# Two chained 3x3 convolution layers on one core: gates widened before the transpose, copies in thirds, the last four convolutions in another order

### Which function is being tuned?

```python
# x: 16 images, 32 channels, 32x32; all convolutions are 3x3, 32 -> 32 channels, padding 1
p = mean(x, axis=(2, 3))
rweights = softmax(sigmoid(bn(relu(bn(p @ rw1.T)) @ rw2.T)) @ rw3.T + rb3, axis=1)
w = einsum('be,eoihw->boihw', rweights, experts)          # one kernel for each image, of 16 experts
out = conv(x, w)                                          # "first" convolution
cw = sigmoid(bn(relu(bn(mean(out, axis=(2, 3)) @ ca_w1.T)) @ ca_w2.T))
out = out * cw[:, :, None, None]                          # channel gate
sp = concatenate([mean(out, axis=1), max(out, axis=1)])   # per pixel, over channels
out = out * sigmoid(bn(conv7x7(sp, sa_w)))                # spatial gate
y = out + x
z = pact(bn(conv(y, wquant(w1))), a1)                     # "second" convolution, 8-bit levels
z = pact(bn(conv(z, wquant(w2))), a2)                     # "third" convolution, 8-bit levels
return pact(requant(z, a3 / 255) + requant(y, a3 / 255), a3)
```

### Which lines change?

The gates lose the transpose, the copy, the product with `lanes` and the zeroed tile: ScalarE now writes each pixel's gate 32 times side by side (`gate_wide`), and TensorE transposes that straight into the bank of a row. The copies of the mixed kernels out of PSUM are cut finer, so that the first taps wait for fewer. The last four convolutions run second(0), third(0), second(1), third(1), and the casts to f16 are shared by three engines. The last four taps of third(1) are done for rows 0 and 1 first, then for rows 2 and 3, and the closing steps go by pairs of rows. The counts of idle products change.

```diff
-        STAGES = [(0, 0), (0, 1), (1, 0), (1, 1), (2, 0), (2, 1)]
-        EMPTIED_FIRST = {(0, 1): (0, 0), (1, 0): (0, 1), (2, 0): (1, 0), (2, 1): (1, 1)}
+        STAGES = [(0, 0), (0, 1), (1, 0), (2, 0), (1, 1), (2, 1)]
+        EMPTIED_FIRST = {(0, 1): (0, 0), (1, 0): (0, 1), (2, 0): (1, 0), (2, 1): (2, 0)}
...
         def bank(kind, u, i):
-            if kind and u:
+            if kind == 1 and u:
                 return (turn_ps[:, 0:HALF], turn_ps[:, HALF:2 * HALF], gate_ps[:, :], misc_ps[:, :])[i]
...
# GpSimd
+            def second_input(u, i):
+                pool.wait_ge(*emptied(1, u, i))
+                nc.gpsimd.tensor_copy(qa[:, 2 * u + i % 2, HALF * (i // 2):HALF * (i // 2 + 1)], levels1[:, 2 * u + i % 2, i // 2, :])\
+                  .then_inc(q_pool, 1)
+            add_x(0)
+            residual(0)
+            second_input(0, 0)
+            add_x(1)
+            residual(1)
             for u in range(UNITS):
+                if u:
+                    second_input(u, 0)
                 for r in range(Q):
                     pool.wait_ge(res_ok, Q * u + r + 1)
...
# ScalarE
+            def mixed_copies(u):
                 act.wait_ge(mix_mm, 1)
+                for b, a in ((1, 1), (1, 2), (2, 2)):
+                    for r in range(Q):
+                        src, dst = mixed_copy(u, r, b, a, a + 1)
+                        nc.scalar.activation(dst, src, ACT.Copy).then_inc(mixed_act, 1)
...
-            def gate_turned(u):
-                act.wait_ge(gturn_mm, u + 1)
-                nc.scalar.activation(gate_t[:, u, :], gate_ps[:, :], ACT.Copy).then_inc(gturned, 1)
+            def gate_widen(u, r):
+                act.wait_ge(sgate_ok, 2 * (u + 1))
+                if u:
+                    act.wait_ge(spread_mm, Q * (u - 1) + r + 1)
+                nc.scalar.activation(gate_wide[:, r, :, :], gate_px[:, r, :, :, :].rearrange("p k h s -> p (k h s)").unsqueeze(2)
+                                     .to_broadcast([P, HCHUNKS * Q, C]), ACT.Copy).then_inc(wide_ok, 1)
...
             spatial_gate(0)
+            gate_widen(0, 0)
             chan_hidden(1)
+            gate_widen(0, 1)
             chan_gate(1)
-            gate_turned(0)
+            gate_widen(0, 2)
+            gate_widen(0, 3)
...
             for i in (0, 2):
                 quantise(1, 0, i)
+            second_input(0, 2)
             halo(1)
+            quantise(2, 0, 0)
+            quantise(2, 0, 2)
+            for r in range(Q):
+                finish(0, r)
             for i in (0, 2):
                 quantise(1, 1, i)
-            quantise(2, 0, 0)
-            quantise(2, 0, 2)
-            finish(0, 0)
-            finish(0, 1)
+            second_input(1, 2)
             quantise(2, 1, 0)
+            finish(1, 0)
+            finish(1, 1)
             quantise(2, 1, 2)
-            finish(0, 2)
-            finish(0, 3)
-            for r in range(Q):
-                finish(1, r)
+            finish(1, 2)
+            finish(1, 3)
...
# VectorE
             def gates(u):
                 for r in range(Q):
                     apply_gate(u, r)
+                    if (u, r) == (0, 0):
+                        chan_gate(1)
...
                 quantise(1, u, 1)
                 quantise(1, u, 3)
-                for i in range(Q):
-                    second_input(u, i)
+                second_input(u, 1)
+                second_input(u, 3)
...
             def results(u):
-                quantise(2, u, 1)
-                in_steps(u, 0)
-                quantise(2, u, 3)
-                for r in range(Q):
-                    if r < 3:
-                        in_steps(u, r + 1)
-                    add_residual(u, r)
+                for r in (0, 2):
+                    quantise(2, u, r + 1)
+                    in_steps(u, r)
+                    in_steps(u, r + 1)
+                    add_residual(u, r)
+                    add_residual(u, r + 1)
...
-            gates(1)
             dve.wait_ge(bn_ok, 1)
             second_inputs(0)
+            gates(1)
+            results(0)
             second_inputs(1)
-            results(0)
             results(1)
...
# TensorE
-            def spread_gates(u):
+            def spread_gates(u, r):
+                pe.wait_ge(wide_ok, Q * u + r + 1)
...
-                        mm = nc.tensor.matmul(gate_bank(u, r)[quad(col), :], lanes[quad(r), col, :], gate_t[quad(r), u, :], start=True, stop=True)
+                for k in range(HCHUNKS):
+                    mm = nc.tensor.transpose(gate_bank(u, r)[:, P * k:P * (k + 1)],
+                                             gate_wide[:, r, Q * k:Q * (k + 1), :].rearrange("p q c -> p (q c)"), ident)
+                mm.then_inc(spread_mm, 1)
...
-            keep_warm(22, early)
+            keep_warm(29, early)
...
-            keep_warm(6, early)
+            keep_warm(3, early)
             for n in range(TAPS):
                 tap_products(0, 0, n)
...
-                if n == 6:
+                if n == 5:
                     turn_pixels(0, 2)
                     turn_pixels(0, 3)
...
+            keep_warm(4, gate_ps[:, :])
+            for r in range(Q):
+                spread_gates(0, r)
+                if r == 0:
+                    chan_gate(1)
+                keep_warm(1, gate_ps[:, :])
             turn_pixels(1, 0)
             turn_pixels(1, 1)
-            keep_warm(12, gate_ps[:, :])
+            keep_warm(2, gate_ps[:, :])
...
-                if n == 6:
+                if n == 5:
                     spatial_conv(1)
-            turn_gates(1)
-            keep_warm(2, turn_ps[:, 0:HALF])
-            spread_gates(1)
+            for r in range(Q):
+                spread_gates(1, r)
             pe.wait_ge(*emptied(1, 0, 0))
-            keep_warm(12, early)
+            keep_warm(4, early)
+            for n in range(TAPS):
+                tap_products(2, 0, n)
             for n in range(TAPS):
                 tap_products(1, 1, n)
-            for u in range(UNITS):
-                for n in range(TAPS):
-                    tap_products(2, u, n)
+            pe.wait_ge(*emptied(2, 0, 0))
+            keep_warm(8, early)
+            for n in range(TAPS - 4):
+                tap_products(2, 1, n)
+            for rows in ((0, 1), (2, 3)):
+                for n in range(TAPS - 4, TAPS):
+                    tap_products(2, 1, n, rows)
```

More of the change, by code:

```diff
@@ L41 @@
 NSMALL = CW2 + P
-MASK, DIAG, LANE, IDX = 0, Q, Q + OE, 2 * Q + OE
+MASK, DIAG, IDX = 0, Q, Q + OE
 NCONST = IDX + P
@@ L125, in build @@
         s_exp = sb("s_exp", [P, 2 * CHUNKS * Q])
-        s_gate = sb("s_gate", [P, UNITS, HCHUNKS, Q, C])
-        gate_t = sb("gate_t", [P, UNITS, HALF])
-        lanes = sb("lanes", [P, Q, C])
+        gate_px = sb("gate_px", [P, Q, HCHUNKS, 2, 2])
+        gate_wide = sb("gate_wide", [P, Q, HCHUNKS * Q, C])
         nsmall = sb("nsmall", [C + 1, 6])
@@ L177, in build @@
         sconv_mm, sexp_ok, sgate_ok = sem("sconv_mm"), sem("sexp_ok"), sem("sgate_ok")
-        gturn_mm, gturned, lanes_ok, szero_ok = sem("gturn_mm"), sem("gturned"), sem("lanes_ok"), sem("szero_ok")
-        spread_mm, gated = sem("spread_mm"), sem("gated")
+        wide_ok, spread_mm, gated = sem("wide_ok"), sem("spread_mm"), sem("gated")
         y_dve, y_pool, resid_ok = sem("y_dve"), sem("y_pool"), sem("resid_ok")
@@ L183, in build @@
         band_ok = sem("band_ok")
-        q_ok, ratio_ok, total_ok, res_ok = sem("q_ok"), sem("ratio_ok"), sem("total_ok"), sem("res_ok")
+        q_pool, q_act, q_dve, ratio_ok, total_ok, res_ok = sem("q_pool"), sem("q_act"), sem("q_dve"), sem("ratio_ok"), sem("total_ok"), sem("res_ok")
         dve_step, pool_step = sem("dve_step"), sem("pool_step")
@@ L197, in y_inner @@
             return y[:, u, r, W:W + HALF]
-        STAGES = [(0, 0), (0, 1), (1, 0), (1, 1), (2, 0), (2, 1)]
-        EMPTIED_FIRST = {(0, 1): (0, 0), (1, 0): (0, 1), (2, 0): (1, 0), (2, 1): (1, 1)}
+        STAGES = [(0, 0), (0, 1), (1, 0), (2, 0), (1, 1), (2, 1)]
+        EMPTIED_FIRST = {(0, 1): (0, 0), (1, 0): (0, 1), (2, 0): (1, 0), (2, 1): (2, 0)}
         def stage(kind, u):
-            return 2 * kind + u
+            return STAGES.index((kind, u))
         def gate_bank(u, r):
@@ L306, in _ @@
             step(nc.gpsimd.memset(half_neg[:, :], -0.5))
-            nc.gpsimd.memset(s_gate[:, :, :, :, :], 0.0).then_inc(szero_ok, 1)
             pool.wait_ge(par_in, 16)
@@ L313, in _, with add_x @@
             bn_constants()
-            nc.gpsimd.tensor_copy(lanes[:, :, :], const_sb[:, LANE:LANE + Q].unsqueeze(2).to_broadcast([P, Q, C])).then_inc(lanes_ok, 1)
             weight_terms()
-            for u in range(UNITS):
+            def add_x(u):
                 pool.wait_ge(xb_in[u], 16 * 4)
@@ L321, in _, with residual @@
                         nc.gpsimd.tensor_tensor(y_inner(u, r), conv[:, u, r, :], xb[:, u, r, :], ALU.add).then_inc(y_pool, 1)
+            def residual(u):
```

(72 more changed lines are left out.)

6 lines of the change are left out of this document (removed).

### What did one profiled run look like?

One profiled execution on the slowest core, in us unless ns is written; L12 is line 12 of the kernel. 1 busy time (PEld: TensorE's weight loads), 2 busy tenths in 40 slices (PEclk: granted clock), 3 DMA queues, 4 the chain that ended last, 5 costly groups with the idle time before them and its releaser, 6 DMA issues.

```text
span 108.4 us, 4348 instructions
## 1 busy us (share of the span) xinstructions
PE 84.5 (78%) x1976; PEld 48.7 (45%) x1976; DVE 56.1 (52%) x140; ACT 34.0 (31%) x77; POOL 27.6 (25%) x52
## 2 busy tenths in 40 slices
PE   5993999999989999889789999866999945660000
PEld 2331329367544556545245664223788733440000
DVE  1266345890048736744993502399401909919900
ACT  3344200870068200558040001604001305508720
POOL 4070202000000800001981000097600000432990
PEclk9999679999999999999999999999999999999555
DMA  1996224312333322100000000000000000150882
GB/s 50 390 420 247 97 80 145 99 30 84 92 103 97 99 76 62 66 0 0 0 9 6 0 6 0 6 0 0 6 0 6 6 6 0 34 172 6 234 264 77
DMA packets 4129, 8.33 MB, mean 77 GB/s; under 512 B 784, under 2 KB 1552, under 8 KB 4112
## 3 DMA queue, kind: packets, MB, share of 16 engines
q1 hardware_dynamic: 3312, 6.82, 18.7%
q0 software_dynamic: 512, 1.05, 3.1%
q10 hardware_dynamic: 288, 0.20, 0.6%
HBM read 5.96 MB, written 2.10 MB: 74 GB/s over the span
## 4 chain that ended last, share of the span: by engine, by line
PE 63%; POOL 11%; issue 7%; DMA 6%; ACT 5%; DVE 4%; SPq 1%; POOLq 0%; DVEq 0%
PE conv_ps L732 18%; PE conv_ps L744 9%; PE trio_ps L744 7%; DMA xa<-in_x 6%; POOL y L321 6%; PE conv_ps L856 5%; POOL out L330 5%; PE conv_ps L756 4%; PE trio_ps L756 4%; PE trio_ps L816 3%; PE misc_ps L829 3%; PE trio_ps L711 3%; ACT levels L407 1%; DVE conv L594 1%; PE misc_ps L744 1%
## 5 line engine op out<-in xcount | busy, mean ns | idle before, releaser
L732 PE MATMUL conv_ps<-xa,mixed 32*32 32x496 f32 (+3 forms) x576 | 19.3, 580 | 0.1
L856 PE MATMUL conv_ps<-idle 128*128 128x512 f16 x61 | 18.4, 445 | 1.2 <-DVE idle L467 1.2
L732 PEld LDWEIGHTS conv_ps<-xa,mixed 32*32 32x32 f32 x576 | 10.5, 104 | 6.4 <-issue 3.1
L330 POOL DMA_DIRECT2D out<-conv x16 | 8.3, 525 | 19.8 <-ACT conv L412 19.8
L580 DVE TENSOR_REDUCE stats<-trio_ps 128x16 f32<-128x512 f32 x16 | 9.9, 682 | 5.2 <-PE trio_ps L816 5.2
L321 POOL TENSOR_TENSOR y<-conv,xb 128x512 f32<-128x512 f32 x4 | 5.9, 1506 | 26.2 <-DVE conv L594 26.2
L744 PE MATMUL trio_ps<-y,w_int 32*32 32x496 f32 (+3 forms) x216 | 9.5, 580 | 1.9 <-POOL y L321 1.9
L744 PE MATMUL conv_ps<-y,w_int 32*32 32x496 f32 (+3 forms) x288 | 10.0, 580 | 1.0 <-POOL y L321 1.0
L856 PEld LDWEIGHTS conv_ps<-idle 128*128 128x128 f16 x61 | 6.1, 109 | 9.2 <-issue 3.5
L744 PE MATMUL misc_ps<-y,w_int 32*32 32x496 f32 (+3 forms) x72 | 9.5, 580 | 0.0
L744 PEld LDWEIGHTS trio_ps<-y,w_int 32*32 32x32 f32 x216 | 5.9, 103 | 4.3 <-POOL y L321 2.3
(11 more groups left out here) (130 smaller groups left out, 125.0 us busy)
## 6 DMA issues: line engine op xcount, KB each, us to landing
xa<-in_x SPq DMA_DIRECT2D x4, 512.0 KB, 5.4
xb<-in_x SPq DMA_DIRECT2D x8, 256.0 KB, 3.1
out<-conv SPq DMA_DIRECT2D x16, 64.0 KB, 2.0
out<-conv POOLq DMA_DIRECT2D x16, 64.0 KB, 2.1
ex<-in_experts SPq DMA_DIRECT2D x1, 576.0 KB, 7.2
band<-in_band_rows SPq DMA_DIRECT2D x1, 384.0 KB, 3.0
w_raw<-in_w_rows SPq DMA_DIRECT2D x2, 144.0 KB
w_cols<-in_w_turned SPq DMA_DIRECT2D x2, 144.0 KB
```

What stands on the lines that cost most here:

```text
L330: pool.dma_start(out_b[u, r, 1, s], conv[quad(2 + s), u, r, :]).then_inc(low_done, 16)
L732: return nc.tensor.matmul(dst, mixed[quad(row), u, a, b, s::2], src[:, rows + top:rows + low, left + b - 1:right + b - 1], start=start, st ...
L856: nc.tensor.matmul(ps, idle[:, 0:P], idle[:, :], start=True, stop=True)
```

### What were the times without the change?

| what | value |
| --- | --- |
| device time, median of 3 | 109.16 us |
| the profiled execution: its own time, its span | 110.21 us, 108.4 us |
| TensorE busy | 84.5 us, 78% of the span |
| VectorE, ScalarE, GpSimd busy | 56.1, 34.0, 27.6 us |
| TensorE's share of the chain that ended last | 63% |
| last product to the end of the span | 97.3 to 108.4 us |
| instruction queue q8 | 15 packets, 0.25 MB |

### Did it help?

The kernel now needs 5.1% less time.

| what | before | after |
| --- | --- | --- |
| device time, median | 109.62 us (4 runs) | 103.6 us (4 runs, 103.45 to 104.3) |
| ratio, 95% interval | | 0.9493 [0.9395, 0.9591] |
| the profiled execution: its own time, its span | 110.21, 108.4 us | 104.3, 102.4 us |
| TensorE busy | 84.5 us (78%) | 86.1 us (84%) |
| VectorE, ScalarE, GpSimd busy | 56.1, 34.0, 27.6 us | 56.7, 39.1, 26.3 us |

On a second chip the changed kernel took 103.86 us beside 110.48 us, a ratio of 0.9382 [0.9324, 0.9441]. TensorE, VectorE and GpSimd did about as much work as before, ScalarE 5.1 us more. What went is idle time of TensorE: its busy time rose by 1.6 us while the span fell by 6.0 us.

A forecast was written before the change was run, and what follows sets the result against it. TensorE was taken to bound the kernel, with 63% of the chain of waits. Reordering 3.7 us, unit 0's gates 1.2, routing 0.8 and finer copies 0.4 sum to 6.1 us: 103.1 us forecast, between 100.6 and 106.5.

The forecast's parts named there:

- The gaps: Behind second(0): third(0) shrinks the 7.1 us gap to about 2.8, saving 4.3; a new gap of about 2.7 opens behind second(1).
- The pauses: Third convolutions: split by the slower second(1), each meets one pause of about 1.2 us, so some 2.1 of 4.5 us go.
- The paired rows: Last taps of third(1) and closing steps: no gain forecast, as VectorE and ScalarE pass the row pairs on in series.
- the tail after the last product: From the last product to the end: stays about as long, with fewer stores left but row pairs passed in series.
- Unit 0's gates: From s_exp to the first multiplication: 4.4 us to about 2.5; with channel gate 1 now between VectorE's multiplications, 1.2 us remain.
- The routing: Six idle products on the chain take 2.62 us; more idle work ahead should hold the clock and give 0.8 us.
- the copies: Copies of the mixed kernels out of PSUM, cut finer: a gain of 0.4 us.
- The rival: Clock falls to half in second(0) or third(1), pauses stay: some 6 us back, about 109 us; within 2% had 0.12.

### Why was the prediction right, and where it was not?

The forecast was 103.1 us by a sum of 6.1 us; the kernel took 103.6 us, and the span fell by 6.0 us. The main cause is the stretch behind second(0), the second convolution of unit 0: from its end until the closing steps can begin it fell from 30.4 to 26.0 us, 4.4 of the 6.0 us. The larger part of that, 2.4 us, is pauses on the chain, in which TensorE stands still without a releaser (4.55 us before, 2.18 after); 1.7 us is the gap between the two second convolutions (7.10 us before, 2.77 and 2.62 us in two places after). With the old order of the last four convolutions put back in the changed kernel, the time was 107.06 us, some 2.5 to 3.5 us more, with 4.91 us of pauses on the chain; with the last taps unpaired the span was 1.4 us longer, with 3.65 us of them. So the order and the pairs keep pauses off the chain; the shorter gap they share with the new gates.

- The gaps, right in size. That the 7.1 us between the two second convolutions would shrink to about 2.8 us by running third(0), the third convolution of unit 0, there: 2.77 us. That a new gap of about 2.7 us would open between second(1) and third(1): 2.62 us. The second is the time of two quantisations and the cast behind them, as forecast. The first is not: the last cast had ended 2.3 us into it, and TensorE was busy for all 2.77 us with the spread of unit 1's gates and four idle products. And the order is not what wins this: with the old order put back beside the new gates the gap was 5.03 us, less than the 5.39 us of the two gaps, while with the old gates the order cuts it to 5.94 us (3.51 and 2.43). Either one shortens the gap without the other, and the prediction gave all of the 1.6 us to the order. That the sizes fit is in part luck.
- The pauses, right on the chain, but not for the reason given. The prediction had three pauses (4.5 us) become two of 1.2 us, because the slower second(1) stands between the third convolutions. There are still three: 1.46 us in third(0), 0.72 us at the head of second(1), and one of 0.6 us in third(1) that falls right behind the 224th product, where rows 0 and 1 are complete, and so is off the chain. That is a matter of place: with 36 small products more, three pauses of 4.21 us lay on the chain and the time was 106.1 us. The profile's packets of 16.5 KB, 3.5 us apart, and the 128 pairs between pauses point to what they are, though no run shows it directly: TensorE has used up its instructions and waits for the next block. The Trainium skill, page "Runtime: NRT & Kernel Launch", section "Instruction fetch mechanics", states that an engine's instructions are refilled in blocks of 16 KiB, 256 instructions, with the next fetched while the current one runs, at a cost that is mostly hidden. The trace agrees with the block (128 pairs of weight load and product); it differs on the cost, 1.46 us a block where 128 pairs take 2.0 us.
- The paired rows, the step that failed. The change does the last four taps of third(1) for rows 0 and 1 first. The prediction let the tail after the last product stay about as long and gave the pairs nothing, because VectorE and ScalarE pass the rows on in series. They do: from the first rows done to the end it is 11.75 us, 0.6 us more than before. But with the pairs that count begins before third(1) is finished, at 90.65 us, while its last products end at 93.9 us; so after the last product only 8.5 us are left (9.5 us on the second chip, where the clock did not fall behind 92 us), where 11.1 us stood. With the last four taps done for all rows again, the span was 103.8 us instead of 102.4: the pairs are worth 1.4 us. Most of that is the third pause: without pairs 1.23 us of it stand on the chain, which then has three, 3.65 us. In the old kernel, where that pause came after 179 products of third(1), the pairs gave nothing that can be told from the runs.
- Unit 0's gates, too large. 1.2 us were forecast; the stretch from the spatial convolution to second(0) lost 0.82 us. From the end of s_exp to VectorE's first product it is 1.7 us shorter (3.95 to 2.23 us), but from there to second(0) it takes 5.40 us instead of 4.46: the channel gate now stands between VectorE's first two products, as the prediction said, and VectorE's two adds took 1.87 us instead of 1.66.
- The routing, too small, and the copies, right. 0.8 us were forecast for the clock and 1.2 us came in the profiled executions (first(0), the first convolution of unit 0, starts at 18.89 instead of 20.50 us, 1.61 us earlier, of which 0.43 are the copies'); 0.4 us were forecast for the finer copies and 0.43 us came (1.41 to 0.98 us from the first copy to the first product). Put alone into the old kernel, the seven more idle products were worth 1.1 us in the trace and 0.65 us on the median of ten runs, since without them the clock falls in some executions only.
- The rival, that the clock falls and the pauses stay, did not come about: the granted clock was 1.00 from the routing to 92 us, and where it then fell, TensorE was off the chain.

So the sum was right in part by misses that cancel. From second(0)'s end to the end of the span 3.8 us went where 3.7 were forecast; but without the pairs, which were given nothing, the pauses' term would have been 0.9 us and not 2.1, and the closing steps took 0.6 us longer. Ahead of second(0) the gates were 0.4 us too large and the routing 0.4 us too small. And the gain is not the sum of parts that stand alone: all that the change does behind second(0), put alone into the old kernel, took 109.31 us beside 110.48 us, since 45 more products ahead of it place three pauses, 4.19 us, on the chain. That the place of the pauses is worth this much was seen in the traces and, with the small products, by an edit that moves the pauses and hardly anything else; what the pauses are stays argued.

### What carries over to other kernels?

Where a stage is a long row of short products, count them: the pauses come every so many instructions, so taking idle or spread products out ahead of the stage moves them, and a part measured alone can lose the gain that it has in the whole. Order the work so that a pause falls behind the products that the next engine waits for; finishing half of the rows early did that in the changed kernel, and moved the start of its serial closing chain, but not in the old kernel, where the pause fell earlier. When a unit's convolutions wait on each other's results, put another unit's ready stage in the longer gap, and price the new gap that it opens against the old gap as the rest of the change leaves it: here it was 5.03 us and not 7.10 with the new gates and the old order, and the two gaps of the new order are 5.39 us.

### What did the runs show of the hardware that was not expected?

- In the third convolutions and right behind them, where 128 pairs of weight load and product take some 2 us, TensorE stops for 0.6 to 2.3 us with some 128 pairs from stop to stop; inside second(1), where they take 4.3 us, it does not. Shifting the stream by 36 pairs shifted the first pause from 168 to 133 products, by 7 fewer pairs from 168 to 175.
- With 22 idle products ahead of the routing, TensorE's granted clock fell to 0.50 (1.2 GHz) between some 11.6 and 15 us in the two traces in which the engine had stood idle before the routing for 2.13 and 2.33 us, and held at 1.00 (2.4 GHz) in the two with 1.51 and 1.91 us. The same 22 idle products ended earlier or later from run to run, so the same kernel can show either.
